# Two products with one streamed matrix: four banks for turned tiles, and other places for the steps between the products

## What was changed

The transposed tiles use four PSUM banks (`kt % OT`) where they used two (`kt % 2`), so TensorE waits for the eviction of the tile four back, not two back, and the eviction stands three chunks behind the turn, not two. The places of `copy_y`, `scale_y`, `spectrum_high`, `spectrum_low` and the second product get three sets of values. After block 0 the copy moves from +2 to -1, the scaling from +5 to +1, the splits from +5 and +6 to +2, the second product from +6 to +7. After blocks 1 to 6 the scaling moves from +5 to +6, the splits to +7, the second product from +6 to +11. After block 7 the splits stand at +6 and the second product at +8. The transposition `turn_y` stays at +3.

```diff
@@ plan()
             add("turn", own + j, FIRST_KT[b] + j)
-            add("evict", own + j + 2, FIRST_KT[b] + j)
+            add("evict", own + j + 3, FIRST_KT[b] + j)
         if b == LAST:
             continue
-        add("copy_y", after + 2, b)
+
+        copy, scale, second = (-1, 1, 7) if b == 0 else (2, 5, 8) if b == LAST - 1 else (2, 6, 11)
+        add("copy_y", after + copy, b)
         add("turn_y", after + 3, b)
-        add("scale", after + 5, b)
-        add("high", after + 5, b)
-        add("low", after + 6, b)
+        add("scale", after + scale, b)
+        add("high", after + scale + 1, b)
+        add("low", after + scale + 1, b)
         for j in range(tiles):
             if b < LAST - 1 or j < 2:
-                add("second", after + 6 + j, FIRST_KT[b] + j)
+                add("second", after + second + j, FIRST_KT[b] + j)
@@ evict_high(kt)
-                act.activation(at_hi[:, kt % TURNED], turn_ps[:, kt % 2], ACT.Copy).then_inc(at_hi_ready, 1)
+                act.activation(at_hi[:, kt % TURNED], turn_ps[:, kt % OT], ACT.Copy).then_inc(at_hi_ready, 1)
@@ evict_low(kt)
-                dve.tensor_tensor(at_lo[:, kt % TURNED], turn_ps[:, kt % 2], at_hi[:, kt % TURNED].bitcast(F32),
+                dve.tensor_tensor(at_lo[:, kt % TURNED], turn_ps[:, kt % OT], at_hi[:, kt % TURNED].bitcast(F32),
@@ turn(kt)
-                if kt >= 2:
-
-                    pe.wait_ge(at_lo_ready, kt - 1)
+                if kt >= OT:
+
+                    pe.wait_ge(at_lo_ready, kt - OT + 1)
                 for u in range(OT):
                     start = u * WIDTHS[b] + j * P
-                    last = pe.transpose(turn_ps[:, kt % 2, u * P:(u + 1) * P],
+                    last = pe.transpose(turn_ps[:, kt % OT, u * P:(u + 1) * P],
```

## What the kernel has to compute

```python
# x: 4096 x 128, adj: 4096 x 4096, evals: 4096, t: 1, all float32
t_eff  = clip(t[0], 1e-08, None)
x_spec = einsum('nk,nc->kc', adj, x)                 # first product, over all rows of adj
coefs  = exp(-evals * t_eff)[:, None]
out    = einsum('nk,kc->nc', adj, coefs * x_spec)    # second product, over all columns of adj
result = layernorm(x + out, axis=-1, eps=1e-5)
```

## The kernel as it stood

| | |
|---|---|
| median of 3 runs | 265.61 us |
| the profiled execution, its own time | 265.93 us |
| its span, slowest core (core 1) | 264.4 us |
| spans of all cores | 259.1 to 264.4 us |
| TensorE matmuls busy | 234.7 us (89%) |
| VectorE busy | 191.7 us (72%) |
| ScalarE busy | 167.2 us (63%) |
| read from HBM | 69.22 MB, 263 GB/s over the span |

### Profiler output for the unedited kernel

The page is one execution under the profiler, slowest core; times in us unless marked ns, Lnnn a source line. Parts: engine busy times, 40 slices in busy tenths (PEclk is TensorE's granted clock), DMA queues, the critical chain, the costliest instruction groups (busy, mean ns, idle before and its releaser), DMA issues.

```text
span 264.4 us, 4015 instructions; the slowest of 8 cores (259.1 to 264.4 us)
## 1 busy us (share of the span) xinstructions
PE 234.7 (89%) x1152; PEld 194.5 (74%) x1152; DVE 191.7 (72%) x215; ACT 167.2 (63%) x210; POOL 1.9 (1%) x8
## 2 busy tenths in 40 slices
PE   4595983799997999899999999999989999999971
PEld 2594962587885888688878888788868887889950
DVE  1552966677987699678978796879795997696413
ACT  2654964667858487647865686669565867486212
POOL 2000000000000000000000000000000000000000
PEclk9998699599999999999999999999999999999996
DMA  5999999999999969997799969996999599700001
GB/s 65 282 269 292 296 272 358 321 333 353 331 345 333 350 249 338 331 319 294 233 284 320 389 213 302 345 367 227 309 299 348 223 311 300 306 0 4 0 0 43
DMA packets 14053, 69.75 MB, mean 264 GB/s; under 512 B 1600, under 2 KB 1872, under 8 KB 6992
## 3 DMA queue, kind: packets, MB, share of 16 engines
q1 hardware_dynamic: 13824, 69.34, 80.0%
q10 hardware_dynamic: 144, 0.13, 0.1%
q0 software_dynamic: 64, 0.02, 0.0%
HBM read 69.22 MB, written 0.26 MB: 263 GB/s over the span
## 4 chain that ended last, share of the span: by engine, by line
PE 66%; SPq 9%; ACT 7%; DMA 6%; issue 6%; DVE 5%; ACTq 0%; DVEq 0%
PE y_ps L442 17%; PE y_ps L446 17%; PE y_ps L443 17%; SPq L243 7%; ACT a_hi L291 6%; DMA raw<-adj 6%; PE turn_ps L467 5%; PE o_ps L488 4%; PE o_ps L484 2%; PE o_ps L485 2%; SPq L248 2%; DVE s_lo L388 2%; DVE s_sb L381 1%; DVE a_lo L364 1%; PE yt_ps L477 1%
## 5 line engine op out<-in xcount | busy, mean ns | idle before, releaser
L364 DVE TENSOR_TENSOR a_lo<-raw,a_hi 128x1024 fp32r<-128x1024 f32 (+1 forms) x142 | 155.1, 1118 | 47.0 <-ACT a_hi L291 45.7
L291 ACT ACTIVATE a_hi<-raw 128x1024 fp32r<-128x1024 f32 (+1 forms) x142 | 134.5, 969 | 47.1 <-PE y_ps L446 24.5
L442 PE MATMUL y_ps<-a_hi,x_hi 128*128 128x512 f32 (+1 forms) x288 | 109.8, 386 | 8.1 <-ACT a_hi L291 8.1
L443 PE MATMUL y_ps<-a_hi,x_lo 128*128 128x512 f32 (+1 forms) x288 | 105.9, 373 | 0.0
L446 PE MATMUL y_ps<-a_lo,x_hi 128*128 128x512 f32 (+1 forms) x288 | 83.7, 374 | 0.0
L442 PEld LDWEIGHTS y_ps<-a_hi,x_hi 128*128 128x128 f32 x288 | 56.3, 195 | 16.9 <-issue 9.3
L443 PEld LDWEIGHTS y_ps<-a_hi,x_lo 128*128 128x128 f32 x288 | 56.2, 195 | 8.3
L446 PEld LDWEIGHTS y_ps<-a_lo,x_hi 128*128 128x128 f32 x288 | 53.0, 194 | 9.6 <-issue 0.2
L298 ACT ACTIVATE at_hi<-turn_ps 128x512 fp32r<-128x512 f32 x32 | 19.1, 597 | 16.0 <-PE turn_ps L467 16.0
L369 DVE TENSOR_TENSOR at_lo<-turn_ps,at_hi 128x512 fp32r<-128x512 f32 x32 | 22.0, 686 | 6.9 <-ACT at_hi L298 6.9
L467 PE MATMUL turn_ps<-ident,raw 128*128 128x128 f32 x128 | 19.2, 272 | 0.1
(11 more groups left out here) (38 smaller groups left out, 51.9 us busy)
## 6 DMA issues: line engine op xcount, KB each, us to landing
raw<-adj SPq DMA_DIRECT2D x55, 1024.0 KB, 18.1
raw<-adj SPq DMA_DIRECT2D x28, 256.0 KB, 12.8
raw<-x SPq DMA_DIRECT2D x8, 256.0 KB, 9.9
raw<-adj SPq DMA_DIRECT2D x4, 512.0 KB, 16.3
out<-y_sb SPq DMA_DIRECT2D x1, 128.0 KB, 1.8
out<-y_sb ACTq DMA_DIRECT2D x1, 128.0 KB, 2.1
evals_sb<-evals POOLq DMA_DIRECT2D x1, 16.0 KB, 7.5
t_sb<-t POOLq DMA_DIRECT2D x1, 0.5 KB, 7.7
```

Source lines behind the costliest of these rows:

```text
L291: act.activation(split_chunk(a_hi, c), raw_chunk(c), ACT.Copy).then_inc(a_hi_ready, 1)
L364: dve.tensor_tensor(split_chunk(a_lo, c), raw_chunk(c), split_chunk(a_hi, c).bitcast(F32), ALU.subtract).then_inc(a_lo_ready, 1)
L442: pe.matmul(y, x_hi[:, n], hi[:, columns], start=c == FIRST_CHUNK[b] and i == 0, stop=False)
L443: pe.matmul(y, x_lo[:, n], hi[:, columns], start=False, stop=False)
```

## Timing with the edit

New time over old: 0.9714, so faster.

The changed kernel takes 258.06 us (median of 4 runs, 257.42 to 259.06) against 265.72 us before in the same comparison: a ratio of 0.9714, with a 95% interval of 0.9691 to 0.9738, or 7.7 us less.

What follows compares the result with a forecast made beforehand. The prediction took TensorE to bind the kernel from 60 to 240 us. Its sum was 265.6 - 4.8 - 4.7 = 256.1 us, and some tenths for new waits on loads gave 256.5 us, range 253.5 to 260.5 us.

Steps and rivals of the forecast that it cites:

- The waits in front of the second product's low part: TensorE, blocks 1 to 6: six waits, 5.0 us together, nearly all to go as the second product comes five chunks later.
- the 4.8 us in the sum: Amount subtracted from 265.6 us, beside 4.7 us for the start; nearly all of the 5.0 us of low-part waits.
- The start, after block 0: TensorE's waits for block 0's spectrum, 5.6 us, and about 1 us of slow clock could go; counted as 4.7 us.
- some tenths for new waits: Short new waits on loads, added to the sum of 256.1 us to give 256.5 us.
- The cap: Loads limit the gain after block 0: TensorE could come 5.6 us sooner at load 9, no more.
- four banks bring nothing by themselves: Turned tiles' PSUM banks: no wait for one shows before, so no gain alone; the later eviction has room.
- The strongest way to a slower end: ScalarE stopping at chunk 15 and just-in-time loads starve TensorE; start loses 2 us, about 267.5 us; slower had chance 0.04.
- The tail stays: After the last chunk: the tail stays as it is, no change counted.

## Afterwards

### Why the prediction was right, and where its sum was off

The forecast was 256.5 us, in a range of 253.5 to 260.5 us; 258.06 us were measured. Direction and range held, and one term was too large. The main cause of the gain is that TensorE no longer waits for the second product's spectrum in the blocks after block 1: this brought 5.0 of the 7.7 us by itself.

- *The waits in front of the second product's low part, 5.0 us between 60 and 240 us, would go because the product moves back five chunks.* Right, and the main cause of the outcome: with the new places after blocks 1 to 6 alone the kernel took 260.36 us against 265.31 us, and the stage from the transposition of block 1's sum to that of block 7's fell from 167.9 to 162.4 us, with TensorE busy in all of the 160 us from 80 to 240 us. At 5.5 us the term was larger than the 4.8 us in the sum and the 5.0 us in the column of waits: before, one such wait cost 1.05 us (two matmuls that otherwise start 0.23 us apart started at 109.78 and 111.06 us), where the profile names 0.89 us:

```profile
109.78 0.39 PE L485 MATMUL o_ps<-at_lo,s_hi 128*128 128x512 f32 x1
111.06 0.47 PE L488 MATMUL o_ps<-at_hi,s_lo 128*128 128x512 f32 x1 [0.89 <-DVE s_lo L388]
```

- *The start, after block 0, would bring 4.7 us, capped by the loads, with some tenths for new waits.* This is the term that was mis-sized. The cap was read at loads 8 and 9; TensorE keeps catching up with the loads until block 1 is through, and what stopped it was load 15, by way of ScalarE's order. There it stood 2.9 us for the copy of block 1's sum, which ScalarE does behind a split of load 15. The start kept 2.8 us in the median of the cores, and 1.6 us of that went again on six cores, where TensorE ran at or near its 1.2 GHz level behind the wait; so it measured about 1.3 us where 4.7 us had been counted. With that copy two places earlier the kernel took 253.92 us, and with ten early loads of half the bytes (which leaves out part of the first product) 253.32 us; in both the transposition after block 1 is 6.5 to 6.8 us earlier than before the change. So the start had some 6 us in it (with the copy earlier the time fell by 11.4 us, of which the blocks behind gave 5.4), and the handed-back part lies in one step's place.
- *No wait for a bank shows before, so four banks bring nothing by themselves.* True alone (265.24 against 265.31 us), and not the whole story. With the early places after block 0 and two banks, the transposition of one of the core's own tiles stood 5.3 us for its bank, and the kernel took 266.56 us. A resource that nobody waits for in the old profile was the next limit once the work ahead of it moved.
- *The strongest way to a slower end: the early steps and loads that come just in time starve TensorE at the start, 267.5 us.* It did not come about for the whole change. A part of it came near that number, by another path: the places after block 0 with the four banks, and the old places behind, took 266.66 us against 265.60 us. There the start did gain 2.9 us, but the second product after block 1 waited 2.07 us for its low part, where it had waited 0.5 to 1.7 us before, and the clock fell behind the waits.
- *The tail stays.* Right: from block 7's transposition to the end 19.3 us before and 19.2 us after, on the slowest cores.

The sum as measured, by medians of the cores: 2.8 us at the start and 5.5 us in the blocks behind it, less 1.5 us for the clock, make 6.8 us. That the time came within 1.6 us of the forecast is in part luck: the start gave 3.4 us less than was counted, but the blocks behind gave 0.7 us more, 0.4 us had been set aside for new waits, and the slowest core gained 0.9 us more than the median one. The slowest core, by which the time goes, reached the transposition after block 1 at 76.1 us before and at 73.4 us after, and took 168.9 and 164.1 us to the one after block 7: 2.7 and 4.9 us, with 0.1 us in the tail, are the 7.7 us between the spans of 264.4 and 256.7 us. The executions differ in when the loads arrive: the median core's span was 249.1 to 250.7 us in the four executions with the earlier copy, 249.1 us in the profiled one. So about 1 us of the start's term is not settled by one profile each.

### What to carry to other kernels

Where engines run fixed orders that look ahead, a step whose input is ready can be held by an older lookahead step whose load is late; put such a step ahead of the lookahead in the stretches where the loads have no lead. A cap by loads has to be read over the whole stretch until the loads have a lead again, not at the first loads behind the gain. And try the parts of a schedule together as well as apart: here block 0's places lose 0.5% both alone and with the banks, and the whole change is nevertheless 0.9% better than blocks 1 to 6 alone.

### What the runs showed of the hardware

The low clock behind a new wait was not expected. On core 2 of the changed kernel a wait of 2.9 us had 3.3 us at a granted clock of 0.54 behind it, while a core that waited 1.2 us at the same place kept 1.00. The length of the wait does not settle it: in the kernel with only the early places after block 0 and the four banks, core 6 stood 2.8 us at that place, until 72.8 us, and its granted clock stayed at 1.00 from 73 to 80 us. The Trainium skill, "TensorE: Matmul & The Clock Gate", section "What's actually happening", says that the array has two clock states, 1.2 and 2.4 GHz, set by how busy it has been. The trace agrees in kind: matmuls of 512 columns took 0.63 us in the one and 0.39 us in the other, starting 0.43 and 0.23 us apart.
